# Expert layer: routing weights by DRAM broadcast rows and GpSimd instead of by TensorE broadcast

## What was changed

`comb` itself is turned at step 10 (expert by token), copied to SBUF, stored to DRAM, and read back block by block as rows that are broadcast over the partitions, four row buffers in turn. GpSimd gates blocks 0 to 9 and multiplies all blocks but 0 by the weights, 11 steps behind the gate; from block 10 on VectorE gates, reading the up projection from PSUM, and ScalarE copies no more. The down projection runs 12 steps behind. The up projection has two PSUM banks, its copy two buffers, and there are 14 buffers for gated blocks. The split of the weights into two rounded parts is gone.

```diff
-NHID = 8
+NHID = 14
 WUCH = 8
+NC = 4
+EARLY = 10
...
-        su = piece(S)
-        hid = piece(NHID, S)
+        hid_a = piece(8, S)
+        crow = piece(NC, S)
...
-        cs = piece(NT, P)
-        combT = piece(S, dt=F32R)
+        combT = head_words[0:E, WORKR - S:WORKR]
...
+        su = piece(2, S, lane="B")
+        hid_b = piece(NHID - 8, S, lane="B")
+        hid = [hid_a[:, i, :] for i in range(8)] + [hid_b[:, i, :] for i in range(NHID - 8)]
...
+        c_rows = nc.dram_tensor("c_rows", (E // 2, 2, 1, S), F32, kind="Internal").ap()
...
-        LC, LD = 5, 6
+        TURN, LW, LD = 10, 11, 12
...
+            def up_bank(j):
+                return bk[(2, 4)[j % 2]]
...
-                        for c in range(2, -(-NJ // WUCH)):
-                            sp.wait_ge(sem["wu_low_in"], 16 * c)
-                            load_wu(c)
+
+                        def load_c(j):
+
+                            if j > NC:
+                                sp.wait_ge(sem["hid_done"], j - NC)
+                            k = (j - 1) % NC
+                            sp.dma_start(crow[:, k, :], c_rows[j - 1].broadcast_to([2, P // 2, S])).then_inc(sem[f"c_in{k}"], 16)
+
+                        sp.wait_ge(sem["combT_done"], 1)
+                        sp.dma_start(c_rows.rearrange("a b o s -> (a b o) s"), combT).then_inc(sem["c_stored"], 16)
+                        sp.wait_ge(sem["c_stored"], 16)
+                        for j in range(1, NC + 1):
+                            load_c(j)
+                        for t in range(TURN, NJ + LD):
+                            c = t // WUCH + 1
+                            if t % WUCH == 0 and 2 <= c < -(-NJ // WUCH) or t == TURN:
+                                sp.wait_ge(sem["wu_low_in"], 16 * c)
+                                load_wu(c)
+                            if NC < t - LW + NC < NJ:
+                                load_c(t - LW + NC)
...
+                        if j == 1 and A:
+                            pe.wait_ge(sem["combT_done"], 1)
...
-                        mm(bk[6][:, :], wd[:, j, :], hid[:, j % NHID, :], start=(j == 0), stop=(j == NJ - 1)).then_inc(sem["down_made"], 1)
+                        mm(bk[6][:, :], wd[:, j, :], hid[j % NHID], start=(j == 0), stop=(j == NJ - 1)).then_inc(sem["down_made"], 1)
 
                     def gate_up(j):
                         c = slice(j * P, (j + 1) * P)
@@ -756,33 +783,29 @@
                         if j % WCH == 0:
                             pe.wait_ge(sem["wg_low_in"], 16 * (j // WCH + 1))
                         mm3(bk[j % 2][:, :], wg_h[:, c], wg_l[:, c], laneA.xT_h[:, :], laneA.xT_l[:, :]).then_inc(sem["g_made"], 1)
-                        if j:
-                            pe.wait_ge(sem["u_kept"], j)
+                        if j == 1:
+                            pe.wait_ge(sem["lg_exp"], 1)
+                        if j >= 2:
+                            pe.wait_ge(sem["act1_done"], j - 1)
                         if j % WUCH == 0:
                             pe.wait_ge(sem["wu_low_in"], 16 * (j // WUCH + 1))
                         lo = slice(j % WUCH * P, (j % WUCH + 1) * P)
-                        mm3(bk[2][:, :], wu_h[:, c], wu_l[:, j // WUCH % 2, lo], laneA.xT_h[:, :], laneA.xT_l[:, :]).then_inc(sem["u_made"], 1)
-
-                    def weights(j):
-
-                        if j == 1:
-                            pe.wait_ge(sem["comb_ask"], 1)
-                            for t in range(NT):
-                                last = nc.tensor.transpose(bk[4][:, t * P:(t + 1) * P], cs[:, t, :], ident)
-                            last.then_inc(sem["comb_turned"], 1)
-                            pe.wait_ge(sem["combT_done"], 1)
-                        else:
-                            pe.wait_ge(sem["hid_done"], j - 1)
-                        g, el = divmod(2 * (j - 1), 16)
-                        rows = slice(32 * g, 32 * g + 32)
-                        mm(bk[4][:, :], sel_r[rows, 64 * el:64 * el + P], combT[rows, :], start=True, stop=True,
-                           tile_position=(32 * g, 0)).then_inc(sem["c_made"], 1)
+                        mm3(up_bank(j), wu_h[:, c], wu_l[:, j // WUCH % 2, lo], laneA.xT_h[:, :], laneA.xT_l[:, :]).then_inc(sem["u_made"], 1)
+
+                    def turn_weights():
+
+                        pe.wait_ge(sem["comb_ask"], 1)
+                        if B:
+                            pe.wait_ge(sem["relu_done"], 1)
+                        for t in range(NT):
+                            last = nc.tensor.transpose(bk[3][0:E, t * P:(t + 1) * P], comb[:, t, :], ident)
+                        last.then_inc(sem["comb_turned"], 1)
 
                     def experts(t):
                         if t < NJ:
                             gate_up(t)
-                        if 1 <= t - LC < NJ:
-                            weights(t - LC)
+                        if t == TURN:
+                            turn_weights()
                         if 0 <= t - LD < NJ:
                             down(t - LD)
...
-                            if j >= 1:
-                                act.wait_ge(sem["act1_done"], j)
-                            act.wait_ge(sem["u_made"], j + 1)
-                            ac(su, bk[2][:, :], ACT.Copy).then_inc(sem["u_kept"], 1)
+                            if j < EARLY:
+                                act.wait_ge(sem["u_made"], j + 1)
+                                ac(su[:, j % 2, :], up_bank(j), ACT.Copy).then_inc(sem["u_kept"], 1)
...
-                        link(V.tensor_tensor(comb, comb, csum.rearrange("p (a o) -> p a o", o=1).broadcast_to([P, NT, E]), ALU.mult))
-                        for t in range(NT):
-                            c4 = cs[:, t, :].rearrange("p (g h e) -> p g h e", h=2, e=16)
-                            ins = V.tensor_copy(c4[:, :, 0, :].bitcast(F32R), comb[:, t, :].rearrange("p (g e) -> p g e", e=16))
-                        link(ins)
-                        for t in range(NT):
-                            c4 = cs[:, t, :].rearrange("p (g h e) -> p g h e", h=2, e=16)
-                            ins = V.tensor_tensor(c4[:, :, 1, :], comb[:, t, :].rearrange("p (g e) -> p g e", e=16), c4[:, :, 0, :], ALU.subtract)
-                        ins.then_inc(sem["comb_ask"], 1)
-
-                    def weighted(j):
-
-                        if j == 1:
-                            dve.wait_ge(sem["comb_turned"], 1)
-                            V.tensor_copy(combT, bk[4][:, :]).then_inc(sem["combT_done"], 1)
-                        dve.wait_ge(sem["act1_done"], j + 1)
-                        dve.wait_ge(sem["c_made"], j)
-                        V.tensor_tensor(hid[:, j % NHID, :], hid[:, j % NHID, :], bk[4][:, :], ALU.mult).then_inc(sem["hid_done"], 1)
-
+                        V.tensor_tensor(comb, comb, csum.rearrange("p (a o) -> p a o", o=1).broadcast_to([P, NT, E]), ALU.mult)\
+                            .then_inc(sem["comb_ask"], 1)
+
+                    def keep_weights():
+                        dve.wait_ge(sem["comb_turned"], 1)
+                        V.tensor_copy(combT, bk[3][0:E, :]).then_inc(sem["combT_done"], 1)
+
+                    def gated(j):
+
+                        if j == EARLY:
+                            dve.wait_ge(sem["act1_done"], EARLY)
+                        dve.wait_ge(sem["silu_done"], j + 1)
+                        dve.wait_ge(sem["u_made"], j + 1)
+                        if j >= NHID:
+                            dve.wait_ge(sem["down_made"], j - NHID + 1)
+                        V.tensor_tensor(hid[j % NHID], sg[:, j % 2, :], up_bank(j), ALU.mult).then_inc(sem["act1_done"], 1)
...
-                        if A and 1 <= j - LC < NJ:
-                            weighted(j - LC)
+                        if A and j == TURN:
+                            keep_weights()
+                        if A and EARLY <= j < NJ:
+                            gated(j)
...
-                        Q.tensor_tensor(hid[:, j % NHID, :], sg[:, j % 2, :], su, ALU.mult).then_inc(sem["act1_done"], 1)
+                        Q.tensor_tensor(hid[j % NHID], sg[:, j % 2, :], su[:, j % 2, :], ALU.mult).then_inc(sem["act1_done"], 1)
+
+                    def weighted(j):
+
+                        pool.wait_ge(sem["act1_done"], j + 1)
+                        pool.wait_ge(sem[f"c_in{(j - 1) % NC}"], 16 * ((j - 1) // NC + 1))
+                        Q.tensor_tensor(hid[j % NHID], hid[j % NHID], crow[:, (j - 1) % NC, :], ALU.mult).then_inc(sem["hid_done"], 1)
...
                     for j in range(NJ + LD):
-                        if A and j < NJ:
+                        if A and j < EARLY:
                             gated(j)
+                        if A and 1 <= j - LW < NJ:
+                            weighted(j - LW)
```

(2 more changed lines are left out.)

## What the kernel has to compute

```
shared = silu(x @ sg_w.T) * (x @ su_w.T) @ sd_w.T
scores = sigmoid(x @ gate_w.T) + gate_bias          # 64 experts, 8 groups
masked_scores = scores * mask                       # mask keeps the best 4 groups
topk_w, topk_i = top_k(masked_scores, 6)
topk_w = topk_w / (topk_w.sum(-1) + 1e-8)
comb = zeros(T, 64).at[arange(T)[:, None], topk_i].add(topk_w)
h = silu(einsum('th,eih->eti', x, eg_w)) * einsum('th,eih->eti', x, eu_w)
routed = einsum('eti,ehi,te->th', h, ed_w, comb)
out = shared + routed
```

## The kernel as it stood

| | before |
|---|---|
| median of 3 runs | 2756.74 us (2748.93 to 2770.82) |
| profiled execution: time, span | 2764.53 us, 2762.8 us |
| TensorE busy | 2289.2 us (83%) |
| VectorE busy | 1687.7 us (61%) |
| ScalarE busy | 1184.1 us (43%) |
| GpSimd busy | 941.9 us (34%) |
| mean granted TensorE clock | 0.923 of full speed |

### One profiled run, no edit

The page is one execution under the profiler, slowest core; times in us unless marked ns, Lnnn a source line. Parts: engine busy times, 40 slices in busy tenths (PEclk is TensorE's granted clock), DMA queues, the critical chain, the costliest instruction groups (busy, mean ns, idle before and its releaser), DMA issues. The chain is left out here.

```text
span 2762.8 us, 30732 instructions
## 1 busy us (share of the span) xinstructions
PE 2289.2 (83%) x10272; PEld 1317.1 (48%) x10272; DVE 1687.7 (61%) x3074; ACT 1184.1 (43%) x2512; POOL 941.9 (34%) x717
## 2 busy tenths in 40 slices
PE   2979888897888888798887978889887988879475
PEld 1645554554445455455454545454554554545212
DVE  3523588536865379645885368743786457853494
ACT  3534454334544365343653445433553435534320
POOL 0204244241533325232352325333252433523150
PEclk9989999899999999999999999999899999989755
DMA  7111044202422024310442014320253103420160
GB/s 296 39 51 48 31 146 137 82 13 67 160 88 90 21 89 161 106 33 29 130 149 94 13 56 156 103 89 15 87 161 101 47 28 122 154 87 16 36 200 17
DMA packets 108943, 245.23 MB, mean 89 GB/s; under 512 B 11488, under 2 KB 20704, under 8 KB 107872
## 3 DMA queue, kind: packets, MB, share of 16 engines
q1 hardware_dynamic: 108768, 243.05, 26.9%
HBM read 231.87 MB, written 11.14 MB: 88 GB/s over the span
## 5 line engine op out<-in xcount | busy, mean ns | idle before, releaser
L1417 POOL TENSOR_TENSOR work<-work 128x512 f32<-128x512 f32 x264 | 338.7, 1283 | 516.2 <-ACT work L991 487.6
L1300 DVE TENSOR_TENSOR work<-work,bank 128x512 f32<-128x512 f32 x256 | 176.1, 688 | 458.1 <-PE bank L778 458.1
L909 ACT ACTIVATE work<-score_banks,work 128x128 f32<-128x128 f32 (+3 forms) x512 | 264.3, 526 | 423.1 <-DVE work L1197 422.9
L525 PE MATMUL bank<-work_b,ident_r 128*128 128x512 f32 x512 | 314.9, 700 | 109.2 <-DVE work_b L1112 107.9
L1104 DVE TENSOR_TENSOR_SCAN work_b<-work_b 128x512 f32<-128x512 f32 x256 | 366.1, 1430 | 54.7 <-POOL work_b L1383 37.7
L1383 POOL TENSOR_TENSOR work_b<-work_b 128x512 f32<-128x512 f32 x176 | 229.3, 1303 | 301.1 <-DVE work_b L1104 221.4
L987 ACT ACTIVATE work<-score_banks 128x512 f32<-128x512 f32 x264 | 157.9, 598 | 334.4 <-PE score_banks L469 332.5
L750 PE MATMUL bank<-work 128*128 128x512 f32 x528 | 297.8, 649 | 0.0
L1197 DVE TENSOR_REDUCE work<-score_banks 128x2 f32<-128x256 f32 (+3 forms) x256 | 204.0, 817 | 106.2 <-PE score_banks L639 105.7
L636 PE MATMUL score_banks<-work 64*128 64x128 f32 (+3 forms) x1024 | 215.7, 500 | 13.6 <-POOL work L1392 9.9
L469 PE MATMUL score_banks<-xT_h_a,workr 128*128 128x512 f32 x552 | 227.0, 411 | 0.0
(11 more groups left out here) (227 smaller groups left out, 4143.7 us busy)
## 6 DMA issues: line engine op xcount, KB each, us to landing
work_b<-bc_rows SPq DMA_DIRECT2D x352, 256.0 KB, 3.6
headr<-bc_rows SPq DMA_DIRECT2D x160, 256.0 KB, 3.5
workr<-wqk_split SPq DMA_DIRECT2D x64, 512.0 KB, 4.9
workr<-wg_low SPq DMA_DIRECT2D x24, 704.0 KB, 4.4
work<-in_wd SPq DMA_DIRECT2D x24, 704.0 KB, 4.1
workr<-wu_low SPq DMA_DIRECT2D x32, 512.0 KB, 3.7
wqk_split<-workr SPq DMA_DIRECT2D x16, 256.0 KB, 10.6
work<-in_wg SPq DMA_DIRECT2D x1, 2112.0 KB, 17.3
```

Source lines behind the costliest of these rows:

```text
L525: mm(bk[7][:, :], ident, hc[:, m % 2, :], start=(m % DS == 0), stop=(m % DS == DS - 1))\
L909: ac(prob[:, p % 2, j, PROB_OFF[qb]:PROB_OFF[qb] + N], score_part(p, qb, j), ACT.Exp, bias=nmax[:, c:c + 1], accum_out=rsum[:, p % 2, c:c ...
L1417: Q.tensor_tensor(hid[:, j % NHID, :], sg[:, j % 2, :], su, ALU.mult).then_inc(sem["act1_done"], 1)
```

## Expected

TensorE was taken to set the time where the change acts: 2757 - 128 gained + 50 given back = 2679 us, and some us for TensorE running slower behind new gaps gave 2688 us, range 2640 to 2745 us.

## Timing with the edit

Run time went up by 26.8%.

The change made the kernel slower: 3496.07 us median (3490.72 to 3498.76, 4 runs) against 2752.84 us (2747.09 to 2770.82) of the kernel before beside it, a ratio of 1.268 (95% interval 1.262 to 1.275). The forecast was 2688 us.

A forecast was written before the change was run, and what follows sets the result against it.

The forecast's parts named there:

- TensorE sets the time of an expert step, and the broadcasts on it are worth about 110 us: Steady expert steps: TensorE has no gap, and removing 32 weight broadcasts a pass at 0.43 us saves 110 us in eight passes.
- The up projection's wait for ScalarE (15.8 us) goes away: Up projection: the doubled copy buffer and the turn at step 10 should remove its waits for ScalarE, 15.8 us.
- The store and the first row loads, about 3.6 us each, hold one down projection for 1 us: Step 13 of each pass: the weight store and first row loads, about 3.6 us each, give back 1 us.
- GpSimd's multiply and the norm's power hold the tail, some 5 us a pass: Twelve down projections after the last gate: GpSimd's multiply costs 4 us, its wait at the norm's power 1.3 us.
- The strongest way to the other side: Tail: gaps leave TensorE at its lower clock, each pass loses 18 us and not 6, time about 2773 us.

## Review

### Why the prediction was wrong

The main cause of the measured outcome: each block's weight rows are loaded by one DMA whose access pattern has the two experts' rows outermost, and it fills only two of the 16 DMA engines (DMA share 0.13 = 2/16). 256 KB then take 5.34 us, one transfer follows the other without a gap (49 GB/s, never fewer than two packets open), and 32 blocks need 32 x 5.34 = 171 us a pass, more than the whole expert stage of 114 us took before. With the same rows loaded by two transfers of 64 partitions each, and no other change, the kernel took 2640.8 us instead of 3496.07 us; with four rows outermost a block took 2.67 us and the kernel 2824.77 us.

The Trainium skill states the rule behind it, in "DMA: Bandwidth & Descriptors", section "Why a DMA increments its semaphore by 16 and not by 1": the slowest dimension of each access pattern that is not 1 decides, and the DMA gets the largest number of engines up to 16 that divides both sizes. The trace agrees: by that rule 128 partitions and 2 rows make 2 engines (share 0.13), 128 and 4 make 4 (share 0.26). In the same page of the Trainium skill, the section "Rules for kernel authors" says that an outermost dimension smaller than 16 confines the whole DMA to at most that many engines, and advises to put one that is a multiple of 16 outermost. The trace agrees here too: with 64 partitions outermost GpSimd waited 85 us for rows and not 1094 us.

Point by point:

- *TensorE sets the time of an expert step, and the broadcasts on it are worth about 110 us.* Right for the mechanism. With the loads split, the kernel gained 2763.78 - 2640.8 = 123 us, and 32 idle matmuls a pass of the broadcast's shape took 95 us of it back. The size for one was low: in one pass the 27 that stand in steps with gates cost 0.51 us each, and in the steady part one costs 0.63 us. The prediction read 0.43 us from the start of the broadcast to the start of the down projection, but the step shrank from 2.89 to 2.26 us. The rest, 0.2 us, lies in the neighbours: the matmul after the up projection starts 0.33 us behind its last matmul when it is a broadcast and 0.23 us when it is a down projection, and the gate's second matmul starts 1.20 us after a down projection that follows a broadcast and 1.10 us after one that follows the up projection.
- *The up projection's wait for ScalarE (15.8 us) goes away.* Right: it does not appear after. What stands there is 2.8 us for GpSimd's gates, and 9.4 us for a load of its weights, which landed late while the slow rows ran.
- *The store and the first row loads, about 3.6 us each, hold one down projection for 1 us.* This step failed. The 3.6 us were taken from the scan's loads because both move 256 KB as broadcast rows. But the scan's pattern is one row to 128 partitions and the new one is two rows to 64 partitions each, and that shape, not the size, sets how many engines work. A time from issue to landing was also used where a rate was wanted: with four loads in flight the question is how often one lands. The term of 1 us a pass was about 106 us: in one pass the stage took 204.3 us, and 97.9 us with the loads split. With rows that come in time the term was right: there the down projection of block 1 waited 0.84 us.
- *GpSimd's multiply and the norm's power hold the tail, some 5 us a pass.* Right in kind once the rows come in time, and somewhat high: with the loads split the waits of one pass's tail were 3.3 us, and those before all down projections 32 us in eight passes, where the forecast gave back 50 us. In the changed kernel this was hidden behind the rows. With this and the low price of a broadcast, the kernel with split loads came out 47 us under the 2688 us of the forecast.
- *The strongest way to the other side was a lower clock behind the gaps, at 2773 us.* The clock did fall: in the expert stage TensorE was granted 0.74 of full speed in the mean (0.97 before), a mix of its levels of 2.4 and 1.2 GHz, and with the waits between them most down projections of the tail took 2.07 us instead of 1.12 us. It was not the cause: in the tail TensorE still waited about 3.27 us for GpSimd before each (2.07 + 3.27 = 5.34 us, the rows' beat), so a faster TensorE would have waited longer. With the loads split the clock in the stage was 0.99 and no such loss appeared. The real opposite case, rows that arrive at two engines' speed, was not considered, though the access pattern stands in the diff.

### What to carry to other kernels

Before a duration is borrowed from another transfer of the same size, compare the outermost dimension on both sides: a broadcast written as few rows times many partitions may run on only so many DMA engines. For loads in a ring of buffers, price the rate, bytes over engines at work, and set it against the step; the DMA share in a stretch with only these loads (here 0.13) tells how many engines work. A matmul taken off TensorE can be worth more than the distance between two starts, since its neighbours' gaps go with it; compare whole steps.

### What the runs showed of the hardware that was not expected

- The time of the row load was inverse to the outermost count: 5.34 us at 2, 2.67 us at 4, for the same 256 KB. The packets open at a time were two and four.
- While the slow row loads ran, other transfers issued from the same queue landed late: the 512 KB loads of the up projection's low part landed after 10.2 us in the median (3.7 us before, 4.8 us with the split loads), and the store of the output after 14.8 us (2.3 us before, 3.0 us with the split loads). Whether they waited for their turn in the queue or for the two busy engines, no run separates.
- A 32-row matmul between full ones cost a steady step 0.63 us at full clock, although it stands 0.43 us from the next start.
